# Running VectorE's multiply-adds one field ahead on the first tile in every slot

**Profiler page.** One profiled execution on the slowest core, in us unless ns is written; L12 is line 12 of the kernel. 1 busy time (PEld: TensorE's weight loads), 2 busy tenths in 40 slices (PEclk: granted clock), 3 DMA queues, 4 the chain that ended last, 5 costly groups with the idle time before them and its releaser, 6 DMA issues.

```text
span 690.7 us, 10121 instructions
## 1 busy us (share of the span) xinstructions
PE 643.9 (93%) x2792; PEld 482.7 (70%) x2792; DVE 492.9 (71%) x1513; ACT 394.4 (57%) x1319; POOL 508.5 (74%) x358
## 2 busy tenths in 40 slices
PE   0489999999999999999999999999999999999997
PEld 0167777677777777777776777777777777777767
DVE  2578878787878768676687768675788876766660
ACT  2155666576657465564666656563575756555560
POOL 6788888888897868776688878866779874556550
PEclk9999999999999999999999999999999999999999
DMA  6543932313132221312213131311213221000000
GB/s 208 131 113 80 311 99 43 94 37 97 40 85 52 49 84 17 92 37 69 60 18 104 31 92 37 86 48 21 84 36 87 50 69 60 5 0 6 0 1 2
DMA packets 76939, 45.44 MB, mean 66 GB/s; under 512 B 57664, under 2 KB 60608, under 8 KB 76626
## 3 DMA queue, kind: packets, MB, share of 16 engines
q1 hardware_dynamic: 71762, 43.51, 22.2%
q0 software_dynamic: 5120, 1.29, 2.6%
HBM read 41.49 MB, written 1.97 MB: 63 GB/s over the span
## 4 chain that ended last, share of the span: by engine, by line
PE 82%; DVE 9%; POOL 3%; issue 2%; DMA 2%; SPq 1%; ACT 0%; DVEq 0%
PE l_ps L561 19%; PE l_ps L563 18%; PE l_ps L562 18%; PE l_ps L546 13%; DVE xd L446 8%; PE g_ps L574 5%; PE z_ps L582 5%; POOL e_g L272 3%; PE z_ps L605 1%; PE z_ps L595 1%; PE z_ps L589 1%; DVE xd L442 1%; DMA shifted<-e_dram 1%; DMA e_g<-in_table,idx_all 0%; PE z_ps L596 0%
## 5 line engine op out<-in xcount | busy, mean ns | idle before, releaser
L352 ACT ACTIVATE scaled<-l_ps,ebd 128x128 f32<-128x128 f32 x1216 | 331.4, 384 | 232.1 <-PE l_ps L563 210.2
L446 DVE SCALAR_TENSOR_TENSOR xd<-l_ps,ebd,xd 128x128 f32<-128x128 f32 x1216 | 350.4, 345 | 143.6 <-PE l_ps L563 138.7
L561 PE MATMUL l_ps<-w1h,x1h 128*128 128x512 f32 (+1 forms) x640 | 317.8, 496 | 15.1 <-DVE xd L446 12.6
L292 POOL TENSOR_TENSOR scaled<-scaled 128x1024 f32<-128x1024 f32 x96 | 229.2, 2387 | 124.9 <-ACT scaled L352 124.1
L563 PE MATMUL l_ps<-w1h,x1l 128*128 128x512 f32 (+1 forms) x640 | 248.4, 388 | 0.0
L562 PE MATMUL l_ps<-w1l,x1h 128*128 128x512 f32 (+1 forms) x640 | 248.4, 388 | 0.0
L272 POOL DMA_INDIRECT e_g<-in_table,idx_all x160 | 156.0, 975 | 31.3 <-issue 15.4
L561 PEld LDWEIGHTS l_ps<-w1h,x1h 128*128 128x128 f32 x640 | 120.7, 189 | 73.1 <-issue 30.0
L562 PEld LDWEIGHTS l_ps<-w1l,x1h 128*128 128x128 f32 x640 | 121.2, 189 | 40.1 <-issue 24.1
L546 PE MATMUL l_ps<-shifted,w 120*128 120x512 f32 x224 | 115.9, 604 | 27.2 <-DVE shifted L415 27.2
L563 PEld LDWEIGHTS l_ps<-w1h,x1l 128*128 128x128 f32 x640 | 120.2, 188 | 24.5
(11 more groups left out here) (55 smaller groups left out, 169.2 us busy)
## 6 DMA issues: line engine op xcount, KB each, us to landing
shifted<-e_dram SPq DMA_DIRECT2D x112, 240.0 KB
base<-e_dram SPq DMA_DIRECT2D x16, 240.0 KB
e_g<-in_table,idx_all POOLq DMA_INDIRECT x160, 2.6
gs<-in_f SPq DMA_DIRECT2D x1, 2496.0 KB, 11.6
w<-in_f SPq DMA_DIRECT2D x1, 2496.0 KB, 12.8
eblk<-ebd SPq DMA_DIRECT2D x128, 10.0 KB
e_dram<-e_g SPq DMA_DIRECT2D x16, 80.0 KB
tq<-e_dram SPq DMA_DIRECT2D x64, 16.0 KB
```

The source lines that it names most:

```text
L292: nc.gpsimd.tensor_tensor(s[step + 1], s[step], s[step + 1], ALU.add).then_inc(pool_added, 1)
L352: last = nc.scalar.activation(scaled[:, 2 * ja + tt, i * M:(i + 1) * M], l2_ps[:, 2 + tt, i * M:(i + 1) * M], ACT.Copy, scale=ebd[:, gi, t ...
L446: nc.vector.scalar_tensor_tensor(out=acc, in0=y, scalar=e_col, in1=acc, op0=ALU.mult, op1=ALU.add).then_inc(fma_done, 1)
L561: nc.tensor.matmul(y, xh, w1h[:, rows], start=True, stop=False)
```

**Old kernel.**

| | before |
|---|---|
| median of 3 runs | 694.08 us (693.02 to 695.25) |
| the profiled execution | 692.52 us, span 690.7 us |
| TensorE matmul busy (PE) | 643.9 us, 93% |
| VectorE busy (DVE) | 492.9 us, 71% |
| ScalarE busy (ACT) | 394.4 us, 57% |
| GpSimd busy (POOL) | 508.5 us, 74% |
| chain that ended last | PE 82%, DVE 9%, POOL 3%, issue 2%, DMA 2% |
| L446, the multiply-adds | 1216 instructions, 350.4 us, 345 ns each |
| granted TensorE clock | full speed in every stretch |

**Task.**

```python
e = jnp.stack([tbl_0[ids[:, 0]], ..., tbl_38[ids[:, 38]]], axis=1)      # 512 x 39 x 16
x0 = xk = e
for W in [f0, f1, f2]:                     # 39*39 x 128, then 128*39 x 128 twice
    z = jnp.einsum('bfd,bgd->bfgd', x0, xk).reshape(b, f * g, d)
    cur = jnp.einsum('bpd,pm->bmd', z, W)
    outs.append(cur)
    xk = cur
z = jnp.sum(jnp.concatenate(outs, axis=1), axis=-1)                      # 512 x 384
h = jnp.concatenate([z, dense_ctx], axis=1)
h = jnp.maximum(h @ W_top1 + b_top1, 0.0)
h = jnp.maximum(h @ W_top2 + b_top2, 0.0)
y = h @ W_top3
```

**Modification.** The order of the eight multiply-adds of a slot, as pairs (field of the block, tile), was plain in slots 2 to 7: (0,0) (0,1) (1,0) (1,1) (2,0) (2,1) (3,0) (3,1). In slots 0, 1, 8 and 9 it was (0,0) (1,0) (0,1) (2,0) (1,1) (3,0) (2,1) (3,1). Now all ten slots have the second order. The counts that the semaphore waits use come from the same function, so they follow. No instruction is added or removed, and the four multiply-adds of one tile keep their order.

```diff
-SKEWED = (0, 1, 8, 9)
...
 def fma_order(s):

-    if s in SKEWED:
-        return [(0, 0)] + [x for i in range(FPB - 1) for x in ((i + 1, 0), (i, 1))] + [(FPB - 1, 1)]
-    return [(i, tt) for i in range(FPB) for tt in range(2)]
+    return [(0, 0)] + [x for i in range(FPB - 1) for x in ((i + 1, 0), (i, 1))] + [(FPB - 1, 1)]
```

**Outcome.** Change in run time: -1.2%.

| | before | after |
|---|---|---|
| median of 6 runs each | 693.33 us (692.62 to 695.25) | 684.91 us (684.22 to 686.57) |
| ratio after / before | | 0.9884, 95% interval 0.987 to 0.9899 |
| the profiled execution | 692.52 us, span 690.7 us | 685.11 us, span 683.3 us |
| PE busy | 643.9 us, 93% | 642.6 us, 94% |
| DVE busy | 492.9 us | 507.6 us |

The kernel became 1.2% faster, about 8 us. VectorE's busy time went up by 15 us, without making the kernel slower: each multiply-add takes as long as before, but they overlap one another less.

The account below looks back on a forecast made before the run. The prediction took TensorE to bound the kernel, losing time in waits for VectorE's multiply-adds. Seventeen waits shortened by 0.5 us each made 8.5 us less, for a forecast of 685.7 us, range 683.5 to 688.8 us.

Parts of the forecast that it names:

- TensorE's waits for the multiply-adds: In the changed slots TensorE loses time only waiting for VectorE's multiply-adds: 29 listed waits, 12.6 us in all.
- The fifteen waits of 0.69 and 0.46 us: Ahead of slot 5: nine of 0.69 us and six of 0.46 us, as slot 4 gives TensorE only its units.
- The twelve waits of about 0.25 us: Waits said to follow slot 0, whose order stays, so the change does not touch them.
- About 0.5 us for each: Each of the 17 waits gives back about 0.5 us, even those listed with 0.46 and 0.35 us.
- the bank comes free early: Last multiply-add on tile 0 ends 1.82 us after VectorE's start, not 2.32; its bank comes free 0.5 us earlier.
- the seventeen waits: Fifteen waits ahead of slot 5 and two of 0.35 and 0.38 us, all after plain-order slots and on the chain.
- The sum of 8.5 us: Total saving over the waits after plain-order slots: 17 x 0.5 = 8.5 us less.
- The stated way to a slower kernel: Late VectorE needs about 2.4 us, not 2.12; 0.13 us in 96 slots costs 12.5 us, about 698 us; slower: 0.03.

**Why the prediction was right.**

It forecast 685.7 us in a range of 683.5 to 688.8, and the kernel took 684.91 us; it forecast 8.4 us less than the 694.08 us known then, and the measured ratio of 0.9884 is 8.0 us less, with an interval of 7.0 to 9.0. That the sum comes so close is in part chance; the mechanism behind it is what the runs bear out.

A group of samples runs in ten slots. In each, TensorE fills four banks; VectorE empties two of them, one for tile 0 and one for tile 1, with eight multiply-adds, four dependent ones for each tile, and TensorE needs tile 0's bank first in the next slot. The main cause: in 15 of 16 groups TensorE has no pairs of layer 1 to contract between its units in slot 4, and then waits for the bank of tile 0. VectorE's last multiply-add on that tile ended 0.51 us earlier, because four multiply-adds and not six lie between tile 1's product and TensorE's restart (1.14 against 1.65 us in the chain). With the new order in slot 4 alone the kernel took 685.12 us against 692.53, a ratio of 0.9892; with it everywhere but in slot 4 it took 692.00 us, a ratio of 0.9988.

Point by point:

- That TensorE's waits for the multiply-adds were the place: right. The fifteen waits of 0.69 and 0.46 us behind slot 4 shrank to 0.18 us or less, except the last group's, which shrank to 0.55 us. Two details of the reading were off, without weight for the sum. The twelve waits of about 0.25 us do not follow slot 0 but slot 9, ahead of the next group's slot 0; the order of slot 9 stays too. And slot 4 has nothing besides its units in nine of the fifteen groups only; in the six with a wait of 0.46 us two short matmuls of layer 3 lie in it, so TensorE stops later and is listed as waiting for less.
- About 0.5 us for each, though six of them were listed with 0.46 us: right. The groups got 0.53 us shorter. The listed idle time leaves out the about 0.16 us by which listed matmuls overlap. This agrees with the Trainium skill, Perfetto Trace Analysis, section Per-instruction lifecycle, by which a matmul's end in the profile is estimated and not observed: here matmuls of 512 columns are listed with 0.40 us and start 0.23 us apart.
- That the bank comes free early, and not that VectorE gets done early, is what counts: right. An order for slot 4 whose block took as long, 2.45 us, but whose last multiply-add on tile 0 ended 0.13 us and not 0.51 us sooner, gave a ratio of 0.9978 and not 0.989.
- That each of the seventeen waits lies on the chain: wrong for one, and two others share their gain. The sum of 8.5 us should have been about 8.05 us: 14 groups of 0.53 us, and 0.69 us in the last one. The place in the first group gave nothing that can be seen in the traces. The chain of the kernel before passes sixteen of the seventeen waits, and in the first group it goes through a transfer of the shifted tiles instead (4.18 us, from 42.92 us on). With the new order the wait of 0.35 us behind slot 2 went, but the next pairs for TensorE still wait for that transfer; VectorE could start on them at 47.2 to 48.0 us in six traces, and from there on the group took as long as before. That the gain was given up to the transfer is read from the traces and was not tried by itself.
- In the last group two waits were counted with 0.5 us each. Changing every slot but slot 4 took 0.53 us off it, changing slot 4 alone 0.54 us (20.37 to 19.83), and both together 0.69 us. TensorE comes to slot 4 sooner then, but VectorE runs the eight multiply-adds of slot 3, the sum of `xd`, the 0.68 us of the dense layer's `h1s` and the eight of slot 4 there without a pause; now it is VectorE's own work that sets this stretch.
- The stated way to a slower kernel, the dearer dependent neighbours coming onto the path: it did not happen. They are real, 2.37 us for eight against 2.12 us where VectorE was late, and VectorE's busy time rose by 15 us, but with the new order in slots 2, 3, 5, 6 and 7 alone the period of a group stayed at 36.99 us against 37.00. In these slots of groups 1 to 14 TensorE also contracts pairs of layer 1, listed with about 1.0 us, and by the traces that covers them.

**What to carry to other kernels.**

When two engines hand banks to and fro, look for the slot in which the waiting engine has no other work, and count the instructions on the releasing engine between the last input and the one that frees the first bank needed; their order matters, and not the length of the block. A saving counts once per wait that is really last: two waits behind one another with a busy engine between them shared their gain here, and one ahead of a transfer that ended later gave none. The chain of the kernel before shows which waits count. In an order of dependent chains count every pair of dependent neighbours, since each costs more than an independent one.

**What the runs showed of the hardware.**

VectorE's multiply-adds of 128 columns from PSUM are listed with 0.35 us, but independent ones start 0.26 us apart; one that waits for its neighbour starts about 0.38 us after it, 0.02 us after the neighbour's listed end, so a dependent neighbour costs 0.12 us more (eight with two such pairs took 2.37 us, eight without 2.12 us). The Trainium skill, Perfetto Trace Analysis, section Per-instruction lifecycle, has the listed end of a VectorE instruction as the acknowledged write with which its semaphore goes out, and the traces agree: 0.36 us and then 0.02 us of "issue" ahead of the dependent one. From the end of VectorE's last multiply-add to TensorE's restart it was 0.04 us in each of these chains.
